# Clearing a stage's semaphores during the next stage in a two-layer decoder kernel

### What is the reference?

```python
x = _layernorm(x + _L0_attn_ref(x, W))                 # attention in a window of 64
x = _layernorm(x + _L0_xattn_ref(x, ctx, mask, ...))   # cross-attention, 16 heads, 77 keys
x = _layernorm(x + _L0_ffn_ref(x, ...))                # top 2 of 8 experts, 256 -> 1024 -> 256, gelu
x = _layernorm(x + _L1_attn_ref(x, ...))               # q, k, v by softmax over slots; causal; two slot layers
x = _layernorm(x + _L1_xattn_ref(x, ctx, ctx, ...))    # cross-attention with its own layer norms
x = _layernorm(x + _L1_ffn_ref(x, ...))                # a shared expert and top 2 of 8, silu gates
return x
```

### Which lines change?

An object `Semaphores` makes all semaphores and keeps, for each, the stage after which it is no longer used. `clear_former` clears those of the stages before; it is called in SyncE's stream of each stage, after that stage's first loads in most of them. The second barrier between stages is left out; after the last stage the remaining semaphores are cleared and no barrier follows.

```diff
+class Semaphores:
+    def __init__(self, nc):
+        self.nc, self.stage, self.ended = nc, 0, {}
+    def make(self, name, stages=1):
+        cx = ExitStack()
+        sem = cx.enter_context(self.nc.semaphore(name))
+        self.ended.setdefault(self.stage + stages, []).append((cx, sem))
+        return sem
+    def clear_former(self, sp):
+        for _, sem in self.ended.get(self.stage, []):
+            sp.sem_clear(sem)
+    def next_stage(self):
+        for cx, _ in self.ended.pop(self.stage, []):
+            cx.close()
+        self.stage += 1
+    def clear_last(self):
+        for stage in list(self.ended):
+            for cx, sem in self.ended.pop(stage):
+                self.nc.sync.sem_clear(sem)
+                cx.close()
 class Signal:
-    def __init__(self, cx, nc, name, per=1, sem=None):
-        self.sem = sem if sem is not None else cx.enter_context(nc.semaphore(name))
-        if sem is None:
-            cx.callback(nc.sync.sem_clear, self.sem)
+    def __init__(self, sems, name, per=1, sem=None, stages=1):
+        self.sem = sem if sem is not None else sems.make(name, stages)
...
 # cross_attention, SyncE
             weight("Wo", loaded_o)
+            sems.clear_former(sp)
             if first:
                 router.load(sp, a)
                 after(sp)
...
 # slot_projections, SyncE
         def _(sp):
+            sems.clear_former(sp)
             sp.wait_ge(zeroed.sem, 1)
             clear(sp, zeros)
...
 # causal_attention, SyncE
+            sems.clear_former(sp)
             for q in range(NQ):
                 lower(q)
...
 # slot_layers, SyncE, after the loads of pK, pV, fK, fV
+            sems.clear_former(sp)
             prefetch(sp)
...
 # moe, SyncE
             if not first:
                 router.load(sp, a)
                 routing["load_rest"](sp)
+                sems.clear_former(sp)
...
             for r in range(2, NB):
                 fetch(r)
+            if first:
+                sems.clear_former(sp)
...
 # decoder, between all stages
-                nc.all_engine_barrier()
+                sems.next_stage()
...
 # decoder, after the last stage
-        nc.all_engine_barrier()
+        sems.next_stage()
+        sems.clear_last()
```

More of the change, by code:

```diff
@@ L94, in done, with window_attention @@
         eng.wait_ge(signal.sem, n * per + (per - part))
-def window_attention(nc, X, ident, ps, a, spare, prefetch):
+def window_attention(nc, sems, X, ident, ps, a, spare, prefetch):
     KW = 2 * P
@@ L120, in sig @@
         def sig(name):
-            return Signal(cx, nc, "a_" + name)
+            return Signal(sems, "a_" + name)
         w_loaded, edges, masks = sig("w_loaded"), sig("edges"), sig("masks")
@@ L556, in make_table, with cross_attention @@
         nc.vector.engine_nop().then_inc(self.tabled.sem, 1)
-def cross_attention(nc, X, ident, ps, a, spare, layer, kept_moments=None, router_of=None, after=None, load_rest=None, xn=None, shared=None):
+def cross_attention(nc, sems, X, ident, ps, a, spare, layer, kept_moments=None, router_of=None, after=None, load_rest=None, xn=None, shared=None):
     first = layer == 0
@@ L622, in sig @@
         def sig(name, per=1):
-            return Signal(cx, nc, tag + name, per)
+            return Signal(sems, tag + name, per)
         loaded_q, loaded_kv, loaded_o, consts, bq_scaled = (sig(n) for n in ("loaded_q", "loaded_kv", "loaded_o", "consts", "bq_scaled"))
@@ L1474, with __init__, sig @@
 class Handover:
[L1477 to L1483, removed]
+    def __init__(self, sems):
+        def sig(name, stages):
+            return Signal(sems, "h_" + name, stages=stages)
+        self.summed = [sig(f"summed{g}", 2) for g in range(NG)]
+        self.keys, self.values = sig("keys", 2), sig("values", 2)
+        self.stored = [sig("stored_" + n, 3) for n in ("q", "k")]
+        self.stacked = [sig(f"stacked{v}", 3) for v in range(SLOTS)]
 Q4 = 4
@@ L1512, in stack_quad, with slot_projections @@
             sp.dma_start(dst[r * DH:(r + 1) * DH, :, :], src[:, u, :, c, b, :]).then_inc(hand.stacked[q % SLOTS].sem, 16)
-def slot_projections(nc, XE, ident, ps, scratch, v_all, spare, wide, spread, zeros, clear, hand):
+def slot_projections(nc, sems, XE, ident, ps, scratch, v_all, spare, wide, spread, zeros, clear, hand):
     N = D
@@ L1541, in sig @@
         def sig(name):
-            return Signal(cx, nc, "d_" + name)
+            return Signal(sems, "d_" + name)
         var, rs, h_ready, leaned, zeroed = (sig(n) for n in ("var", "rs", "h_ready", "leaned", "zeroed"))
@@ L1807, in _, with causal_attention @@
                         evict(g, i)
-def causal_attention(nc, ident, ps, scratch, v_all, o_all, spare, wide, hand):
+def causal_attention(nc, sems, ident, ps, scratch, v_all, o_all, spare, wide, hand):
     NQ = B * DC * NU
@@ L1880, in sig @@
         def sig(name):
-            return Signal(cx, nc, "t_" + name)
+            return Signal(sems, "t_" + name)
         masks, ones, v_ready = sig("masks"), sig("ones"), sig("v_ready")
@@ L2107, in _, with slot_layers @@
                     outputs(q, n)
-def slot_layers(nc, XE, ident, ps, a, o_all, spare, prefetch):
+def slot_layers(nc, sems, XE, ident, ps, a, o_all, spare, prefetch):
     NP, NF = 256, 1024
@@ L2135, in sig @@
         def sig(name):
-            return Signal(cx, nc, "e_" + name)
+            return Signal(sems, "e_" + name)
         consts, loaded_p, loaded_f, z_var, z_rs, summed, y_var, y_rs = (sig(n) for n in ("consts", "loaded_p", "loaded_f", "z_var", "z_rs", "summed", "y_var", "y_rs"))
@@ L2294, in _, with moe @@
             pipeline(dve, T, G, [(0, norm_z), (0, of_layer(1, rows_out)), (1, of_layer(1, maximum)), (3, of_layer(1, add)), (4, norm_y)], back=3)
-def moe(nc, XE, W, shared, ident, ps, a, scratch, routing, layer, router=None, moments=None, spread=None, hand=None, result=None):
+def moe(nc, sems, XE, W, shared, ident, ps, a, scratch, routing, layer, router=None, moments=None, spread=None, hand=None, result=None):
     first = layer == 0
@@ L2335, in sig @@
         def sig(name):
-            return Signal(cx, nc, tag + name)
+            return Signal(sems, tag + name)
         if first:
@@ L2354, in moe @@
             y_var, y_rs, leaned, normed, stored = (sig(n) for n in ("y_var", "y_rs", "leaned", "normed", "stored"))
-        added = Signal(cx, nc, "added", sem=routing["by_pool"][2])
+        added = Signal(sems, "added", sem=routing["by_pool"][2])
         block = cx.enter_context(nc.Block())
@@ L2729, in decoder @@
 def decoder(nc, a, out):
+    sems = Semaphores(nc)
     with ExitStack() as cx:
@@ L2777, in decoder @@
         with ExitStack() as hx:
-            hand = Handover(hx, nc)
             with nc.sbuf_tensor("zeros", [P, XW], F32) as zeros, nc.sbuf_tensor("moments", [P, T, 2], F32) as moments, nc.sbuf_tensor("spread", [P, 3, T], F32) as spread:
@@ L2787, in _ @@
                         fill_zeros(pool, zeros)
-                window_attention(nc, X, ident, ps, a, spare, route0["load_early"])
-                nc.all_engine_barrier()
+                window_attention(nc, sems, X, ident, ps, a, spare, route0["load_early"])
+                sems.next_stage()
                 with ExitStack() as rx:
@@ L2795, in router_of @@
                     def router_of(alloc):
-                        made.append(Router(nc, XE, ps, scratch, route0, 0, alloc, lambda name, shape, dt=F32: kept[name], lambda name: Signal(rx, nc, name)))
+                        made.append(Router(nc, XE, ps, scratch, route0, 0, alloc, lambda name, shape, dt=F32: kept[name], lambda name: Signal(sems, name, stages=2)))
                         return made[0]
-                    cross_attention(nc, X, ident, ps, a, spare, 0, moments, router_of, lambda sp: route0["clear"](sp, zeros), route0["load_one"],
+                    cross_attention(nc, sems, X, ident, ps, a, spare, 0, moments, router_of, lambda sp: route0["clear"](sp, zeros), route0["load_one"],
@@ L2799, in decoder @@
                                     shared=v_all[:, :, :].rearrange("p t d -> p (t d)"))
-                    nc.all_engine_barrier()
[L2801 to L2812, removed]
+                    sems.next_stage()
+                    hand = Handover(sems)
+                    moe(nc, sems, XE, W, v_all, ident, ps, a, scratch, route0, 0, router=made[0], moments=moments, spread=spread, hand=hand)
@@ new lines, in decoder @@
+                    sems.next_stage()
+                slot_projections(nc, sems, XE, ident, ps, scratch, v_all, spare, W[:, 0:EARLY], spread, zeros, route1["clear"], hand)
+                sems.next_stage()
+            causal_attention(nc, sems, ident, ps, scratch, v_all, v_all, spare, W[:, 0:EARLY], hand)
+            sems.next_stage()
+        slot_layers(nc, sems, XE, ident, ps, a, v_all, spare, route1["load_early"])
+        sems.next_stage()
+        cross_attention(nc, sems, X, ident, ps, a, spare, 1, xn=v_all)
@@ L2815, in features @@
+        sems.next_stage()
```

(3 more changed lines are left out.)

### What did one profiled run look like?

One profiled execution on the slowest core, in us unless ns is written; L12 is line 12 of the kernel. 1 busy time (PEld: TensorE's weight loads), 2 busy tenths in 40 slices (PEclk: granted clock), 3 DMA queues, 4 the chain that ended last, 5 costly groups with the idle time before them and its releaser, 6 DMA issues. The chain is left out here.

```text
span 1740.7 us, 29028 instructions
## 1 busy us (share of the span) xinstructions
PE 1512.2 (87%) x9966; PEld 1155.0 (66%) x9966; DVE 840.0 (48%) x2045; ACT 702.4 (40%) x1129; POOL 498.5 (29%) x504
## 2 busy tenths in 40 slices
PE   7679957999998698999999698996897599999993
PEld 4458856999997574344443265664675499999992
DVE  3537862444443674776676073543456334323332
ACT  2125513333332464266666532221474231444442
POOL 4548745222222124100000011111456333122222
PEclk9879978999999798699999998998899699999997
DMA  9591124222222979022520150001000122232333
GB/s 280 201 336 65 50 98 151 38 38 37 38 38 28 334 224 148 34 38 42 67 42 3 36 242 1 1 0 33 1 2 1 67 102 81 47 50 47 48 49 109
DMA packets 101606, 141.16 MB, mean 81 GB/s; under 512 B 11133, under 2 KB 89419, under 8 KB 99147
## 3 DMA queue, kind: packets, MB, share of 16 engines
q1 hardware_dynamic: 87162, 120.59, 24.6%
q0 software_dynamic: 14304, 18.75, 6.7%
HBM read 73.25 MB, written 66.06 MB: 80 GB/s over the span
## 5 line engine op out<-in xcount | busy, mean ns | idle before, releaser
L2510 PE MATMUL ps<-m_rowsT,v_all 128*128 128x128 f32 x2496 | 297.2, 278 | 3.8 <-DVE m_rowsT L2622 3.8
L2510 PEld LDWEIGHTS ps<-m_rowsT,v_all 128*128 128x128 f32 x2496 | 289.3, 193 | 16.9 <-DVE m_rowsT L2626 10.1
L2520 PE MATMUL ps<-experts_w,m_hid 128*128 (+1 forms) x1064 | 245.4, 379 | 2.1 <-DVE m_out L2659 1.3
L2445 POOL DMA_INDIRECT sums<-m_out,m_rows x78 | 121.1, 1552 | 406.2 <-DVE m_out L2659 213.9
L2046 ACT ACTIVATE experts_w<-ps 128x512 f32<-128x512 f32 (+1 forms) x304 | 167.8, 574 | 134.4 <-PE ps L2008 93.7
L2520 PEld LDWEIGHTS ps<-experts_w,m_hid 128*128 128x128 f32 x1064 | 194.8, 190 | 25.4 <-issue 2.9
L2077 DVE TENSOR_REDUCE t_nm<-ps 128x1 f32<-128x1024 f32 (+7 forms) x176 | 177.5, 1028 | 70.8 <-PE ps L1977 68.9
L2565 ACT ACTIVATE v_all<-experts_w 128x2048 f32 x78 | 148.3, 1903 | 22.2 <-issue 20.4
L2644 DVE TENSOR_TENSOR m_hid<-ps,m_gate 128x512 f32<-128x512 f32 x55 | 38.0, 691 | 192.1 <-ACT m_gate L2574 191.9
L2005 PE MATMUL ps<-experts_w 98*128 98x512 bf16 (+3 forms) x384 | 114.7, 333 | 6.4 <-ACT experts_w L2046 4.3
L1976 PE MATMUL ps<-experts_w 96*128 96x512 bf16 (+3 forms) x384 | 108.5, 362 | 9.5 <-POOLq L1928 5.5
(11 more groups left out here) (412 smaller groups left out, 2684.8 us busy)
## 6 DMA issues: line engine op xcount, KB each, us to landing
queue_rows<-zeros SPq DMA_DIRECT2D x16, 2080.0 KB, 18.6
experts_w<-in_w_L SPq DMA_DIRECT2D x8, 2048.0 KB, 19.2
experts_w<-in_w_L SPq DMA_DIRECT2D x9, 1536.0 KB, 15.7
m_rows<-queue_rows SPq DMA_DIRECT2D x78, 130.0 KB, 2.1
experts_w<-q_parts SPq DMA_DIRECT2D x48, 128.0 KB, 4.7
experts_w<-k_parts SPq DMA_DIRECT2D x48, 128.0 KB, 7.5
v_all<-sums SPq DMA_DIRECT2D x8, 512.0 KB, 6.6
q_parts<-d_part_q SPq DMA_DIRECT2D x4, 768.0 KB, 7.5
```

The lines of the kernel that those rows point to most:

```text
L2445: pool.indirect_dma_start(sums, bass.IndirectOffsetOnAxis(ap=rows[:, r % NB, :].bitcast(U32)[:, D:D + 1], axis=0), out[:, (lead + r) % 3, ...
L2510: last = nc.tensor.matmul(ps[:, 2 + 2 * m + c // 4, (c % 4) * P:(c % 4 + 1) * P], entering, row, start=(k == 0), stop=(k == DC - 1))
L2520: last = nc.tensor.matmul(ps[:, 1, 0:D], hid[:, n % 2, c * P:(c + 1) * P], leaving, start=(c == 0), stop=(c == FC - 1))
```

### How long did it take before?

| what | value |
|---|---|
| median of 3 runs | 1742.42 us |
| the profiled execution's own time | 1742.59 us |
| its span | 1740.7 us |
| TensorE matmul busy | 1512.2 us (87%) |
| VectorE busy | 840.0 us (48%) |
| ScalarE busy | 702.4 us (40%) |
| GpSimd busy | 498.5 us (29%) |
| granted TensorE clock, mean | 0.928 |

### Did it help?

Run time went down by 0.73%.

The changed kernel takes 1731.2 us (median of 6 runs, 1728.95 to 1732.64) against 1743.3 us of the kernel before in the same runs (1741.48 to 1745.55). The ratio is 0.9927, 95% interval 0.9912 to 0.9941: 10 to 15 us less, 12 us by the medians.

What follows compares the result with a forecast made beforehand. Between stages only SyncE works, with all five compute engines at zero. Gap terms 13.6 - 2.0 - 0.5 + 0.6 + 0.2 = 11.9 us, so 1742.4 - 11.9 = 1730.5 us, expected between 1726 and 1735.5.

Steps and rivals of the forecast that it cites:

- The main cause: Between stages: only SyncE works, clearing semaphores at some 0.055 us each before a second barrier; seven gaps, 13.6 us together.
- not every gap is worth its length: Before the first moe and slot projections, transfers already run in the gap; 2.0 and 0.5 us were subtracted.
- First moe: Gap of 3.0 us before it: expert weights still moving, ScalarE's first copy awaits their landing; 1.0 us counted.
- Slot projections: Gap of 1.4 us before them: transfers running, the vector engine's first input comes from them; 0.9 us counted.
- Slot layers: Gap of 1.4 us before them, plus about 0.6 us because eleven further clears delay the first load.
- First cross-attention: Gap before it, counted at its full length of 1.9 us.
- Causal attention, second cross-attention and second moe: Gaps before these three stages, counted at their full lengths of 1.2, 1.8 and 2.9 us.
- The end: After the last stage the clears stay and only a barrier of 0.2 us goes.
- The way to the other side: Stage queues: about 240 clears delay loads and stores by 13 us, TensorE's clock falls longer; some 1746 us; slower: 0.02.

### Why was the prediction right?

The forecast was 1730.5 us, 11.9 us less; measured are 1731.2 us, 12.1 us less. The main cause is the one that it named: in the kernel before, 202 of the 262 clears stood one by one, at 0.055 us each, between the end barrier of a stage and the second barrier, so that the next stage began 1.2 to 3.0 us late; the change lets it begin at its own end barrier and puts the clears on SyncE's queue inside the stage. Two runs show it. With the second barrier put back alone, and the clears left inside the stages, the kernel took 1733.8 us, so the barrier is worth about 3 us and the clears the rest. With the clears moved ahead of the first loads of each stage, and only one barrier, it took 1742.7 us: nothing gained, though all compute engines started as early as in the changed kernel.

That not every gap is worth its length was right, and stronger than forecast. With the old gaps put back before the first moe and before the slot projections alone the kernel took 1730.5 us; with the old gaps at the other five boundaries alone, 1744.1 us, as long as the kernel before.

The terms of the forecast, beside what the stages show in the profiles. TensorE's idle time in a stage holds the waits without the speed of the matmuls; a stage's length holds both.

- First moe: 1.0 us was counted of a gap of 3.0; nothing came (TensorE was idle for 0.6 us more). The stage starts on transfers, expert weights that are issued before the gap and small loads behind them. Without the gap the weights land 8.4 us after their issue instead of 7.3. GpSimd's scatters of rows then begin 3 us earlier beside them, which is the likely cause and not shown by a run of its own.
- Slot projections: 0.9 us was counted of 1.4; nothing came (0.7 us more idle time). The forecast counted by the stage's first input, which was indeed earlier. What sets the stage comes later: SyncE's zeros, 17 MB, stand ahead of the first store of q, move at 335 GB/s with the gap and without it, and ScalarE's wait for that store ended 62.3 and 62.4 us after the end of the stage before; the wait grew from 2.2 to 5.0 us.
- Slot layers: 2.0 us was counted, gap and late loads together; the idle time fell by 2.2, the stage by 3.0. The first load came 2.05 us earlier and the first matmul 1.9 us earlier.
- First cross-attention: 1.9 us was counted; the idle time fell by 2.3, the stage by 4.6. The other half is the speed of TensorE, which differs from one execution to the next with the same instructions: its 1094 matmuls were busy for 144.2 to 148.6 us, and with the same old gap the stage took 191.7 and 191.8 us in two kernels and 188.2 us in a third.
- Causal attention, second cross-attention and second moe: 1.2, 1.8 and 2.9 us were counted; the idle time fell by 1.2, 2.3 and 3.2, the stages by 0.8, 1.8 and 2.5.
- The end: 0.2 us was counted for the last barrier; nothing came. From the last end barrier to the end of the span it is 2.5 us before and 2.6 us after.

So the mechanism was right, and that the saving came out within 0.2 us of the forecast was in part luck. The five gaps that count were worth some 11 us of idle time where 9.8 were counted; the two behind which transfers move were worth -1.3 where 1.9 were counted. That makes 9.9 us of idle time. The other 2.8 us by the lengths of the stages are TensorE's speed, most of it in the first cross-attention, and the forecast had no term for them. The way to the other side, that the clears in a stage's queue delay what the stage waits for, is real: the run with the clears ahead of the loads is that case, and it came out at the time of the kernel before. The change avoids it by the place of the clears.

### What carries over to other kernels?

Between two stages, count what stands on the path one instruction at a time: here 12 to 48 semaphore clears at 0.055 us each, and a barrier, were 1.2 to 3.0 us in which every compute engine was idle. Moving such work into the next stage's queue paid where nothing that the stage soon waits for stood behind it: behind the first loads, or at the head of the causal attention's queue, where the clears now stand first and the idle time still fell by the whole 1.2 us of the gap. Ahead of loads that a stage waits for it cost what it cost before. A gap was worth its length where the next stage's first work waits for the barrier or for loads that are issued after it. Where that work waits for a transfer that is already under way (the first moe), or where the stage is paced by transfers later on (the slot projections), ending the gap earlier gave nothing. And when stages of two profiles are compared, compare TensorE's idle time beside the length: a stage differed by 3.5 us between two executions with the same gap, and TensorE's idle time in it by 0.2 us.

### What did the runs show of the hardware?

A barrier of all engines right behind another one took 0.33 us in six of eight places (69.84 to 70.17 us in the first, with the second barrier put back); in the kernel before, where SyncE came last, it was through some 0.2 us after the last clear began (1191.55 to 1191.78).

TensorE's granted clock was not the same at the same place of the same instruction sequence: in two kernels that do not differ up to there, in 8 us of the first cross-attention it was 0.79 in one, between its two levels of 1.2 GHz (0.50) and 2.4 GHz (1.00), and 1.00 in the other, and eight matmuls behind the same idle time of 2.18 us took 5.30 and 3.70 us. The Trainium skill, "TensorE: Matmul & The Clock Gate", Part 1, says that the gate's window runs free and does not start anew with a kernel; the two runs are in line with that, and no run here shows the window itself.

A transfer that the next stage waits for became slower when that stage started earlier: from the issue of the expert weights to the first copy of them it was 8.28 us, and 8.35 us with the gap before the first moe put back, where GpSimd's scatters began some 4.6 us after that issue, 8.8 us in the kernel with the second barrier put back, where they began 2.0 us after it, and 9.0 to 9.7 us in four kernels in which they began 1.6 us after it. A store of 768 KB issued behind 17 MB of zeros kept ScalarE, which needs its buffer, waiting for 5.0 us. The Trainium skill, "DMA: Bandwidth & Descriptors", section "Queues, rings and completion order", says that SyncE's transfers have one ring on each DMA engine and that descriptors are consumed there in ring order. The trace agrees: the last zeros, issued at 618.47 us, landed 7.2 us later, and ScalarE's wait for the store, issued behind them at 619.95 us, ended at 627.77 us.
